# A top-1 expert stage on one Trainium2 core: the token gather as two 64-row tiles, blocks of 32 experts by half the groups, and one W1 buffer refilled by channel quarter

### What does this kernel compute?

```python
grouped = x.reshape(b, s // g, g, d)                      # g = 32 tokens
logits = jnp.einsum('bntd,des->bntes', grouped, Wc) + bc + tie
perm = (logits == jnp.max(logits, axis=-3, keepdims=True)).astype(x.dtype)
permuted = jnp.einsum('bntd,bntes->bnesd', grouped, perm)                  # gather
inner = jax.nn.relu(jnp.einsum('bnesd,esdf->bnesf', permuted, W1) + b1)    # up
result_permuted = jnp.einsum('bnesf,esdf->bnesd', inner, W2) + b2          # down
result = jnp.einsum('bnesd,bntes->bntd', result_permuted, perm)
```

### Which lines change?

The blocks are now 32 experts by half of the groups (28 of the 56 token tiles), still 8 blocks. Each gather matmul of 128 rows becomes two, one on array rows 0 to 63 and one on rows 64 to 127, each with 64 columns (32 experts by the 2 groups its 64 tokens hold). A token tile is thus multiplied for 32 experts at the cost in columns of 16, and the number of gather instructions in all is the same, since every token tile is now visited for 4 parts and not 8. Each row tile has two PSUM banks of its own; ScalarE copies those of rows 0 to 63 and VectorE the others, in fills of seven token tiles, four fills for a channel quarter and block. The W1 matmuls have 112 columns and are twice as many. The sums of a half are in two banks, so the halves have different ones. W1 is held once: [128, 4, 32, 32], and each channel quarter is refilled (512 KB, in runs of 32 floats) once the last `up` that reads it is done. `pick` is half as long in elements for a block, and hidden, relu and stores follow the halves.

```diff
     ES, F, N, DT, C = sh.ES, sh.F, sh.N, sh.DT, sh.C
     TT = sh.T // P
     NJ = ES // 4
-    JB = 4
-    BLKS = NJ // JB
+    JB = 8
     EB = 4 * JB
-    FT = max(n for n in range(1, 9) if TT % n == 0)
-    FILLS = TT // FT
+    PARTS = NJ // JB
+    BLKS = 2 * PARTS
+    HT, HN = TT // 2, N // 2
+    R, GP = 2, P // sh.G // 2
+    FT = max(n for n in range(1, BANK // (EB * GP) + 1) if HT % n == 0)
+    FILLS = HT // FT
     PER = FILLS * DT
-    GP = P // sh.G
-    w1_v = a["L0_ffn_W1"].rearrange("g s (p t) f -> p (g s) (t f)", t=DT)
+    TURN = max(n for n in range(1, 9) if TT % n == 0)
+    TURNS = TT // TURN
+    EARLY = 6 * TT // 7
+    w1_v = a["L0_ffn_W1"].rearrange("g s (p t) f -> p t (g s) f", t=DT)
...
-        pick = [sb(f"pick{n}", [P, TT, EB, GP], F16) for n in range(2)]
-        chosen = [sb(f"chosen{n}", [P, EB, N]) for n in range(2)]
-        w1 = [sb(f"w1_{n}", [P, EB, DT, F]) for n in range(2)]
-        hidden = [sb(f"hidden{n}", [P, JB, N]) for n in range(2)]
+        pick = [sb(f"pick{n}", [P, HT, EB, GP], F16) for n in range(2)]
+        chosen = [sb(f"chosen{n}", [P, EB, HN]) for n in range(2)]
+        w1 = sb("w1", [P, DT, EB, F])
...
+        gathered, up_done = [sem(f"gathered_by_rows{r}") for r in range(R)], sem("up_done")
...
+            one(0, 0, 0)
+            one(1, 0, 1)
+            with eng.Fori(1, PARTS) as m:
+                one(2 * m, m, 0)
+                one(2 * m + 1, m, 1)
...
+        def sum_of(j, half):
+            return ps[:, 4 + 2 * half + j // 4, j % 4 * HN:(j % 4 + 1) * HN]
...
-                def load_w1(k, par):
-                    for j in range(JB):
-                        sp.dma_start(w1[par][:, 4 * j:4 * j + 4, :, :].rearrange("p e t f -> p e (t f)"),
-                                     w1_v[:, bass.ds(k * EB + 4 * j, 4), :]).then_inc(w1_in[par], 16)
-                load_w1(0, 0)
+                def load_w1(e, t):
+                    sp.dma_start(w1[:, t, :, :], w1_v[:, t, bass.ds(e * EB, EB), :]).then_inc(w1_in[t], 16)
+                for t in range(DT):
+                    load_w1(0, t)
                 with nc.allow_non_contiguous_dma(reason="b1 as columns"):
...
+                def one(k, e, half):
+                    if half == 0 and not first(k):
+                        for t in range(DT):
+                            sp.wait_ge(up_done, ev(k - 1, DT, t))
+                            load_w1(e, t)
+                        store(k - 1, e - 1, 1)
+                    if half == 1:
+                        store(k - 1, e, 0)
                     if first(k, 1) and k == 1:
...
+                pool.tensor_tensor(pairs[:, :], pieces[:, 0:GP], pieces[:, GP:2 * GP], ALU.add).then_inc(masks, 1)
...
+                        if first(k, 1):
+                            turns = (t0 + FT - 1) // TURN + 1
+                            for n in range(2):
+                                if share(turns, n):
+                                    pool.wait_ge(perm_copied[n], share(turns, n))
+                        else:
+                            for r in range(R):
+                                pool.wait_ge(gathered[r], ev(k - 2, PER, (DT - 1) * FILLS + f))
+                        pool.tensor_tensor(pick[half][:, f * FT:(f + 1) * FT, :, :],
+                                           perm[:, t0:t0 + FT, bass.ds(e * EB, EB)].unsqueeze(3).broadcast_to([P, FT, EB, GP]),
+                                           pairs[:, :].unsqueeze(1).unsqueeze(1).broadcast_to([P, FT, EB, GP]), ALU.mult).then_inc(pick_made, 1)
...
+            def evacuate(eng, r, k, parts):
...
+                        eng.wait_ge(gathered[r], ev(k, PER, n))
+                        to = chosen[t % 2][:, :, f * FT * R * GP:(f + 1) * FT * R * GP]
+                        dst = to.rearrange("p e (t r g) -> p r t e g", r=R, g=GP)[:, r]
+                        src = ps[:, 2 * r + n % 2, 0:FT * EB * GP].rearrange("p (t e g) -> p t e g", t=FT, e=EB)
+                        if r == 0:
...
                     act.wait_ge(up_done, ev(k, DT, DT - 1))
                     if first(k):
                         act.wait_ge(b1_in, 64)
                     if not first(k, 1):
-                        act.wait_ge(hidden_out[par], 8 * (k - par))
-                        act.wait_ge(hid_kept, ev(k - 2, 1))
+                        act.wait_ge(hidden_out[half], 8 * (k - half))
+                        if half == 0:
+                            act.wait_ge(hid_kept, ev(e - 1, 1))
                     for j in range(JB):
-                        act.activation(hidden[par][:, j, :], ps[:, 4 + j, 0:N], ACT.Relu,
-                                       bias=b1[:, bass.ds(k * JB + j, 1)]).then_inc(hidden_made, 1)
+                        act.activation(hidden[half][:, j, :], sum_of(j, half), ACT.Relu,
+                                       bias=b1[:, bass.ds(e * JB + j, 1)]).then_inc(hidden_made, 1)
...
-                def gather(k, par, t):
+                def gather(k, half, t):
                     if first(k):
                         pe.wait_ge(carried.tok_in[t], 16)
                     for f in range(FILLS):
                         n = t * FILLS + f
-                        if first(k) and t == 0 and f == FILLS - 1:
+                        if first(k, 1) and half == 1 and t == 0 and HT + (f + 1) * FT > EARLY >= HT + f * FT:
                             pe.wait_ge(carried.tok_late, 16 * (DT + 2))
                         if t == 0:
                             pe.wait_ge(pick_made, ev(k, FILLS, f))
-                        if n >= 4:
-                            pe.wait_ge(moved[n % 2], share_value(k, n - 4))
-                        elif not first(k):
-                            pe.wait_ge(moved[n % 2], share_value(k - 1, PER + n - 4))
+                        for m in moved:
+                            if n >= 2:
+                                pe.wait_ge(m, ev(k, PER, n - 2))
+                            elif not first(k):
+                                pe.wait_ge(m, ev(k - 1, PER, PER + n - 2))
                         for i in range(FT):
-                            tt = f * FT + i
-                            out = ps[:, n % 4, i * EB * GP:(i + 1) * EB * GP]
-                            rhs = pick[par][:, tt, :, :].rearrange("p e n -> p (e n)")
                             for h in (1, 0):
-                                mm = pe.matmul(out, tok[:, t, tt, h, :], rhs, start=(h == 1), stop=(h == 0))
-                        mm.then_inc(gathered, 1)
-                def share_value(k, n):
-                    return ev(k, PER // 2, n // 2)
-                def up(k, par, t):
-                    n = (t + 1) * FILLS - 1
-                    for m in (n, n - 1):
-                        pe.wait_ge(moved[m % 2], share_value(k, m))
+                                for r in range(R):
+                                    at = slice(64 * r, 64 * r + 64)
+                                    mm = pe.matmul(ps[:, 2 * r + n % 2, i * EB * GP:(i + 1) * EB * GP],
+                                                   tok[at, t, half * HT + f * FT + i, h, :],
+                                                   pick[half][at, f * FT + i, :, :].rearrange("p e g -> p (e g)"),
+                                                   start=(h == 1), stop=(h == 0))
+                                    if i == FT - 1 and h == 0:
+                                        mm.then_inc(gathered[r], 1)
+                def up(k, e, half, t):
+                    for m in moved:
+                        pe.wait_ge(m, ev(k, PER, (t + 1) * FILLS - 1))
+                    pe.wait_ge(w1_in[t], ev(e, 16, 15))
                     if t == 0:
-                        pe.wait_ge(w1_in[par], 32 * (k - par) + 64)
-                        if not first(k):
-                            pe.wait_ge(hidden_made, ev(k - 1, JB, JB - 1))
+                        if not first(k, 1):
+                            pe.wait_ge(hidden_made, ev(k - 2, JB, JB - 1))
                         else:
                             for n in range(2):
-                                pe.wait_ge(perm_copied[n], share(FILLS, n))
+                                pe.wait_ge(perm_copied[n], share(TURNS, n))
                     for j in range(JB):
                         for s in range(4):
-                            mm = pe.matmul(ps[s * F:(s + 1) * F, 4 + j, 0:N], w1[par][:, 4 * j + s, t, :], chosen[t % 2][:, 4 * j + s, :],
-                                           start=(t == 0), stop=(t == DT - 1))
+                            mm = pe.matmul(sum_of(j, half)[s * F:(s + 1) * F, :], w1[:, t, 4 * j + s, :], chosen[t % 2][:, 4 * j + s, :],
+                                           start=(t == 0 and j % 4 == 0), stop=(t == DT - 1 and j % 4 == 3))
                     mm.then_inc(up_done, 1)
```

(101 more changed lines are left out.)

### Where does the old version spend its time?

The page is one execution under the profiler, slowest core; times in us unless marked ns, Lnnn a source line. Parts: engine busy times, 40 slices in busy tenths (PEclk is TensorE's granted clock), DMA queues, the critical chain, the costliest instruction groups (busy, mean ns, idle before and its releaser), DMA issues. The chain is left out here.

```text
span 1729.5 us, 44826 instructions
## 1 busy us (share of the span) xinstructions
PE 1641.4 (95%) x17696; PEld 1435.2 (83%) x17696; DVE 1242.0 (72%) x2043; ACT 736.7 (43%) x1335; POOL 487.1 (28%) x555
## 2 busy tenths in 40 slices
PE   8799999999999999999999999999959989699898
PEld 6799899999889999988999998999858778566665
DVE  5588777788887878787778888787534444877676
ACT  3344434444433444343444444344324344455453
POOL 1322342233243223234322324322222331211120
PEclk9899999999999999999999999999979999899999
DMA  7344554544454454445454445544793225955554
GB/s 213 78 130 114 138 137 127 144 136 114 120 140 131 135 139 129 114 131 142 125 143 137 117 114 141 133 134 140 194 266 94 74 74 113 174 160 167 132 153 142
DMA packets 288191, 235.05 MB, mean 136 GB/s; under 512 B 41360, under 2 KB 232080, under 8 KB 287952
## 3 DMA queue, kind: packets, MB, share of 16 engines
q1 hardware_dynamic: 288080, 233.38, 50.6%
HBM read 183.79 MB, written 49.55 MB: 135 GB/s over the span
## 5 line engine op out<-in xcount | busy, mean ns | idle before, releaser
L588 POOL TENSOR_TENSOR ctxL<-ctx_raw,ctxH 125x512 fp32r<-125x512 f32 x192 | 252.6, 1350 | 8.5 <-ACT ctxH L673 8.5
L604 ACT ACTIVATE probs<-ps,exp_shift 128x750 f32<-128x750 f32 x64 | 56.7, 886 | 417.2 <-DVE exp_shift L706 417.2
L581 POOL TENSOR_TENSOR x<-x,out_bias_row 128x512 f32<-128x512 f32 x64 | 81.3, 1293 | 479.8 <-DMA x<-in_x 472.1
L836 PE MATMUL ps<-probsTL,ctxH 125*128 125x224 f32 x768 | 215.9, 281 | 0.3 <-DVE probsTL L714 0.3
L838 PE MATMUL ps<-probsTH,ctxH 125*128 125x224 f32 x768 | 211.5, 275 | 0.0
L837 PE MATMUL ps<-probsTH,ctxL 125*128 125x224 f32 x768 | 209.8, 273 | 0.0
L836 PE MATMUL ps<-ctxTL,atH 128*96 128x376 f32 (+1 forms) x512 | 173.8, 339 | 6.3 <-DVE x L747 6.3
L837 PE MATMUL ps<-ctxTH,atL 128*96 128x376 f32 (+1 forms) x512 | 172.8, 337 | 0.0
L838 PE MATMUL ps<-ctxTH,atH 128*96 128x376 f32 (+1 forms) x512 | 172.3, 337 | 0.0
L1453 ACT ACTIVATE stage<-ps_down 128x512 f32<-128x512 f32 x224 | 122.0, 642 | 103.3 <-PE ps_down L1541 103.0
L1492 DVE STREAM_TRANSPOSE answers<-stage 128x4096 f32<-128x4096 f32 x28 | 127.6, 4559 | 45.6 <-ACT stage L1453 45.5
(11 more groups left out here) (143 smaller groups left out, 3979.6 us busy)
## 6 DMA issues: line engine op xcount, KB each, us to landing
ctx_blocks<-in_ctx SPq DMA_DIRECT2D x128, 375.0 KB, 6.6
ctx_raw<-in_ctx SPq DMA_DIRECT2D x32, 1500.0 KB
x_pairs<-x_scratch SPq DMA_DIRECT2D x56, 256.0 KB, 3.7
out<-x_pairs SPq DMA_DIRECT2D x56, 256.0 KB, 2.3
tok<-halves_scratch SPq DMA_DIRECT2D x4, 3072.0 KB, 19.8
xn<-in_x SPq DMA_DIRECT2D x32, 256.0 KB, 3.2
x<-in_x SPq DMA_DIRECT2D x32, 256.0 KB, 5.5
x_scratch<-x SPq DMA_DIRECT2D x32, 256.0 KB, 3.2
```

The source lines that it names most:

```text
L581: pool.tensor_tensor(xv, xv, out_bias_row[0:n, :], ALU.add).then_inc(bias_added, 1)
L588: pool.tensor_tensor(ctxL[:, c, :], ctx_raw[:, c, :], ctxH[:, c, :].bitcast(F32), ALU.subtract).then_inc(ctx_low, 1)
L604: act.activation(probs[0:n, q, :].rearrange("p (a b) -> p a b", b=KH), score_view(q), ACT.Exp, bias=shift[0:n, q, 1:2], scale=SCALE, accum ...
L836: pe.matmul(out, lh, rl, start=first, stop=False)
```

### How fast was the old version?

| what | value |
|---|---|
| time, median of 3 runs | 1736.56 us (1736.15 to 1736.75) |
| profiled execution, its own time | 1731.18 us |
| span of its profile | 1729.5 us |
| PE busy | 1641.4 us (95%), 17696 matmul instructions |
| DVE, ACT, POOL busy | 1242.0, 736.7, 487.1 us |
| `ps_up` gather matmuls (L1246) | 3584 instructions, 128x64 f16 on 128 rows x 128 columns |
| `ps_up` W1 matmuls (L1267) | 1024 instructions, 224 columns, f32 (two for each matmul of the program) |
| mean granted TensorE clock of the core | 0.979 of full speed |

### Faster or slower?

The kernel now needs 0.79% more time.

The changed kernel takes 1750.12 us (median of four runs, 1749.29 to 1753.46) against 1736.65 us for the kernel before on the same chip. The ratio is 1.0079, 95% interval 1.0061 to 1.0096: it is 13.5 us slower. The profiled execution spans 1747.3 us, against 1729.5; the kernel before was profiled in an execution of 1731.18 us, 5 us under its median, so the two profiles differ by more than the medians do.

What follows compares the result with a forecast made beforehand. TensorE was taken to bound the up stage: minus 22 us there, plus 10 for relu, some 5 for refill stalls, minus 3 for picks, plus 2 for W2 loads, about minus 8: 1728 us, 8 in 10 between 1700 and 1757.

Steps and rivals of the forecast that it cites:

- twice as many W1 matmuls: Up stage: W1 becomes 64 instructions of 112 columns, estimated 2.3 us a channel quarter, against 2.0 us for 32 before.
- The gather in row tiles: Up stage gather: 112 paired instructions at 18 to 20 ns each, 2.1 us a channel quarter, against 3.6 us before.
- The opposite case of the forecast: TensorE stays at some 31 ns per instruction; gather stays 3.5 us, about 1755 us; slower had 0.39.
- The price of a quarter before: Up stage, kernel before: gather 3.6 us plus W1 2.0 us, 5.6 us for each of 32 channel quarters.
- The new quarter: Up stage, changed kernel: 4.9 us a channel quarter against 5.6, minus 22 us over 32 quarters.
- the ring's part: Gather fills: two banks per row tile and copies of about 0.6 us set about 2.6 us a quarter.
- The relu in front of the copies: ScalarE's eight-piece relu, about 2.2 us, precedes its t = 1 copies: 1.3 us in each of 8 blocks, 10 us lost.
- The W1 refills in small pieces: W1 refills in 128-byte runs: 7 to 10 us a quarter against 5 us between refills, some 5 us of stalls.
- The start and the end: Shorter first picks, minus 3 us; W2 loads starting later, plus 2 us.

### Why the prediction of a small gain was wrong

The forecast was 1728 us, faster; the kernel is slower, at 1750.12 us, ratio 1.0079 (1.0061 to 1.0096). The time lies within the range of 1700 to 1757 us, and the direction was wrong.

**The main cause, and the step that failed.** The forecast made up a channel quarter (one fourth of the channels in one block) from how long its matmuls take and how soon a bank is free; twice as many W1 matmuls were put at 2.3 us of TensorE's own time, and the arrival of their instructions at nothing. But the change makes TensorE want its instructions faster than they come. It halves the width of the W1 matmuls, so a channel quarter has 352 TensorE instructions, weight loads counted, and not 288, while its length without such pauses shrinks from 5.03 to 4.23 us. TensorE then pauses after about every 125 matmuls, whatever they are, and goes on 1.2 to 1.9 us after a 16 KB packet of instructions has arrived; these pauses grew from 12.0 to 36.9 us, of which about 8 us stand at the two jumps of the loop in either kernel. With the W1 matmuls cut in halves in the kernel before, and nothing else, the time is 1747.01 us against 1732.66, plus 14.3 us, with pauses at the same spacing, though 64 narrow matmuls occupy TensorE for 1.74 us and 32 wide ones for 1.72. With the changed kernel's W1 matmuls made half as many and twice as wide (half the experts' weights left out), the ratio to before falls from 1.0079 to 0.9998. The forecast had no term for this, and none for the lowered clock that came with it (18 us, next).

**The account of the stage.** At full clock and without a pause, 32 quarters of TensorE's work are 161 us before (32 x 5.03) and 117 us after (32 x (112 x 17.7 ns + 1.67 us)).

| us | before | after | before, W1 in halves | after, W1 half as many |
|---|---|---|---|---|
| work at full clock | 161 | 117 | 161 | 117 |
| rest of TensorE's busy time, most of it at lowered clock | 7 | 25 | 12 | 17 |
| pauses that nothing shown releases | 12.0 | 36.9 | 25.2 | 19.5 |
| waits for copies of the fills | 0 | 21.2 | 0.6 | 20.5 |
| up stage | 180.6 | 200.6 | 199.2 | 174.4 |

The last column is from an execution 10 us under that kernel's median.

The row tiles gave 44 us; 21 went to waits for copies (two banks for each row tile, and the relu), 25 to more pauses and 18 to the clock. The granted clock of the stage is 0.89 after and 0.96 before, which is some 44 us at the lower level, 1.2 GHz, against 14. It is lowered behind pauses: in the kernel before, after the loop's jump back, 70 gather matmuls take 3.9 us (granted clock 0.50) where 112 take 3.4 at full clock. The clock fell in the changed kernel behind pauses for instructions of 3.7 to 3.9 us (two of these three at jumps of the loop), and also behind a wait of 1.88 us for a copy. How the 18 us divide between the two was not tried; with fewer instructions alone the clock was still 0.91.

**The gather in row tiles: right.** It was put at 18 to 20 ns a matmul and measured 17.7 (56 in 0.99 us), against 30.7 before (112 in 3.44). The page "TensorE: Matmul & The Clock Gate" of the Trainium skill says in Part 3 that matmuls on different row groups run concurrently; the trace agrees. The opposite case of the forecast, TensorE not below 31 ns and so 1755 us, came near the time by luck: it is not what happened.

**The price of a quarter before: mis-sized.** It was put at 5.6 us, from 87 gather instructions in 2.83 us and 32 W1 instructions in 2.01 us. The W1 row lay behind a jump of the loop and began at the lowered clock (0.83 over its length); at full clock it is 1.7 us. The gather row was at full clock, but scaling up 87 instructions to 112 gave 3.6 us where whole runs of 112 take 3.4. The two overlap a little, and one quarter is 5.03 us from start to start. The new quarter, put at 4.9, was 4.23 where nothing interrupted it (the ring's part as forecast, 2.55 us against 2.6; W1 1.7 us against 2.3). The two errors cancel in the difference, 0.8 us against the 0.7 forecast, which is luck, but they hid that the kernel before already took 256 instructions in 4.5 us and the new one would want them in 3.1.

**The relu in front of the copies: right in size, not in effect.** It was put at 10 us; the gather waited 9.9 us for ScalarE. With the relu moved behind the next copies that wait fell to 1.7 us, and 7.0 us of it came back as pauses for instructions; the time was 1747.62 us.

**The W1 refills in small pieces: wrong.** Stalls of 5 us were forecast, from a landing of 7 to 10 us. They landed in 4.9 us (median) and TensorE never waited for them. With runs of 512 bytes instead of 128 the kernel took 1752.03 us, no less.

**The start and the end.** A gain of 3 us at the first picks does not show on its own; the part behind the up stage got 2.5 us shorter where 2 us longer were forecast.

### What carries over to other kernels?

Count TensorE's instructions, with weight loads, against the time in which they are to run, before making matmuls narrower: here 288 in 5.0 us ran freely, in 4.1 us nearly so, and 352 in 5.0 us or less did not, and cutting matmuls in two cost 14 us although TensorE's own time for them was unchanged. Pauses that nothing releases and that come at an even count of instructions, across different lines, are the sign of it. Take the price of a step from a stretch at full clock, and do not expect a shorter wait elsewhere to show in the time while the instruction stream is what is late. The packets of the instruction queue in the trace tell whether it is: here every such pause of the changed kernel ended 1.2 to 1.9 us after one.

### What was not expected of the hardware?

- TensorE's instructions arrived at a limited rate. Away from the loop's jumps, pauses of mostly 0.2 to 1.8 us came 122 to 127 matmuls with their loads apart, or a multiple of that where a packet was there in time; the longest in the changed kernel, 3.7 us at 1303.6 us, came when a transfer of 1.8 MB had kept the DMA engines busy (386 to 469 GB/s), and its packet started only at 1305.0 us. The rate is no constant: 256 instructions in 3.7 us passed without a pause for five quarters of 7.35 us with 32-column matmuls, while the kernel with W1 in halves took 4.4 us for 256 (six quarters of 352 in 36.2 us, 1336.40 to 1372.62 us). In the first of these, instruction packets started 3.3 to 3.9 us apart over the five quarters, and 3.6 to 4.6 us apart in seven later ones with pauses. The packet itself took 0.9 to 1.4 us; the rest is mostly 1.1 us or more from TensorE's going on to the next packet, and about 1.4 us behind that packet. What makes the one interval longer than another stays open; the size of the W1 packets does not.
- Behind a jump back of the loop TensorE stood for 2.4 and then 1.4 us in the kernel before (at 1373 and 1377 us), and for 3.8 us in the changed one. The page "Runtime: NRT & Kernel Launch" of the Trainium skill, section "Instruction fetch mechanics", warns of a stall at a taken branch, without a figure; the traces agree.
- Matmuls of 32 columns on the full array took 25.5 ns each at full clock, while 64-column matmuls alternating between two row tiles take 17.7 ns each.
- 16 refills of 512 KB in runs of 128 bytes landed in 4.9 us, against 4.6 us in runs of 512 bytes.
